# Routing and attention seams: half-row scatters of the last groups, prefilled padding, moved weight splits

### What does this kernel compute?

```python
def _ffn(x):                       # called on a layernorm of x
    xln = _ln(x, ln1_w, ln1_b)
    att_out = sigmoid(xln @ Wr) * (xln @ Wv) @ Wo
    rwkv_state = xln @ Ws
    x = x + att_out
    h = _ln(x, ln2_w, ln2_b)
    confidences = concat([sigmoid(h @ conf_rwkv.T), sigmoid(h @ conf_trans)])
    bids = confidences * capital_shares * sigmoid(h @ w_diff) + h @ W_aff
    winners = argmax(bids)                       # one of 3 experts for each row
    out_rwkv[e] = square(relu(h @ K_rwkv[e])) @ V_rwkv[e]      # e = 0, 1; hidden 1024
    out_trans = h @ W1 * sigmoid(rwkv_state @ W2) @ W3
    return x + (the winner's output) * win_conf / (win_conf + 1e-6)

x = x + 0.5 * _ffn(layernorm(x))
x = x + causal_attention(layernorm(x))
x = x + 0.5 * _ffn(layernorm(x))
```

### What does the change do?

- The last group (7) leaves the general loop of part a and has an order of its own on every engine; group 6's gates and rank come before group 7's.
- Rows of groups 6 and 7 are scattered in halves: the first (z and the token number) once the row's rank is known, the second (residual and gate) after W3. The reads of z for the slots wait for first halves only; group 7's second halves are issued after the first slot's work on GpSimd.
- Padding is no longer scattered: 17 transfers fill the whole table beforehand from a padding array in DRAM, and the first scatter waits for them.
- In the first FFN, the load of V of expert 1 waits for the scatter of group 5, and the splits and the bias of K, V and the attention weights move behind the ranking or into part b.
- At the end of attention, x of the first groups is loaded sooner, and the statistics, normalisation, transposes and low parts of group 0 are moved forward. A drain of GpSimd stands before each slot's store.

```diff
 # sync
+def fill(sp, f, pad, routed, j):
+    sp.dma_start(routed[j * SLOT:(j + 1) * SLOT], pad).then_inc(f["pad"], 16)
 # setup_sync
+    sp.wait_ge(f["x_in"][X_BUFS - 1], 16)
+    for j in range(FILL):
+        fill(sp, f, pad, routed, j)
 # ffn_a_sync
+        if s and g == X_BUFS:
+            for j in range(FILL, NSLOT):
+                fill(sp, f, pad, routed, j)
 # late_sync
+    sp.wait_ge(f["scat"][(NG - 3) % 2], 16 * GT * (NG - 2) // 2)
     sp.dma_start(b.raw_v[1][:].rearrange(flat), v_w[:, 1]).then_inc(s.v, 16)
 # ffn_b_sync
-    sp.wait_ge(f["pad"], 16 * ST)
     for j in range(2):
         sp.dma_start(b.sz[j][:], rg[j][:, :, 0:C]).then_inc(f["s_in"][j], 16)
+    sp.wait_ge(f["late"], 16 * GT * 2)
 # attention_sync
+        fill(sp, f, pad, routed, s)
-        if s == 12:
+        if s == 9:
             sp.wait_ge(a["T"], 2 * QB)
             sp.wait_ge(a["V"], 2 * QB)
+        if s == 12:
             sp.wait_ge(a["S"], chunk_count(12))
-            for g in range(X_BUFS):
...
+        for g in {9: (0, 1), 12: (2, 3)}.get(s, ()):
+            sp.dma_start(b.x[g][:], xg[g]).then_inc(f["x_in"][g], 16)
 # ffn_a_tensor
-    for k in range(NG + 2):
+    for k in range(NG - 1):
...
+    last = NG - 1
+    U(last, 0, 4)
+    W3(last - 2)
+    prefix(last - 2)
+    T2(last - 1)
+    U(last, 4, 5)
+    Wo(last)
+    U(last, 5, 6)
+    bids(last - 1)
+    W1(last - 1, 0, 1)
+    bidT(last - 1)
+    W1(last - 1, 1, 2)
+    prefix(last - 1)
+    T2(last)
+    bids(last)
+    W1(last, 0, 1)
+    bidT(last)
+    W1(last, 1, 2)
+    W3(last - 1, range(0, 2))
+    prefix(last)
+    W3(last - 1, range(2, GT))
+    if s:
+        k_bias(pe, b, s, 0)
+        k_bias(pe, b, s, 1)
+    W3(last)
 # ffn_a_gpsimd
+    def scatter_half(g, h):
+        pool.wait_ge(f["posr"], g + 1)
+        if h:
+            pool.wait_ge(f["rdone"], 2 * g + 2)
+        else:
+            pool.wait_ge(f["z2"], g + 1)
+        for t in range(GT):
+            pool.indirect_dma_start(halves, bass.IndirectOffsetOnAxis(b.posh[g % 2][:, h, t:t + 1].bitcast(U32), 0),
+                                    b.rows[g % 2][:, t, h * HALF:(h + 1) * HALF], None
+                                    ).then_inc(f["late"] if h else f["scat"][g % 2], 16)
 # in scatter
+        if g == 0:
+            pool.wait_ge(f["pad"], 16 * NSLOT)
...
+    rs2(last)
+    for fc in range(CC):
+        lo(last - 1, fc, b.sg[(last - 1) % 2], b.g2T, f["g2hi"], f["g2lo"])
+    scatter_half(last - 1, 0)
+    scatter_half(last, 0)
+    scatter_half(last - 1, 1)
+    return lambda: scatter_half(last, 1)
 # ffn_a_vector
+    rank(last - 2)
+    lo(last - 1, f["hhi"], b.hT, f["hlo"])
+    x2(last)
+    stats2(last)
+    g2(last - 1, 0)
+    bid_sum(last - 1)
+    gates(last - 1)
+    win_first(last - 1)
+    rank(last - 1)
+    g2(last - 1, 1)
+    lo(last, f["hhi"], b.hT, f["hlo"])
+    residual(last - 1)
+    residual(last)
+    bid_sum(last)
+    gates(last)
+    win_first(last)
+    rank(last)
...
+    win_second(last - 1)
+    w3(last - 1)
     if s:
+        split_lo(dve, late, 0, K_ITEMS, s.k_hi, s.k_lo)
+    g2(last, 0)
+    g2(last, 1)
...
 # ffn_b_vector
     slo(0, 0)
     slo(1, 1)
+    if s:
+        dve.wait_ge(s.kb_mm, 2)
+        dve.tensor_copy(b.kbias[:], b.bank(2)[:, 0:2 * HC].rearrange("p (e h) -> p e h", e=2)).then_inc(s.kb, 1)
+        dve.wait_ge(s.kb, 1)
+    kbs(0, 0)
     kbs(1, 1)
+    if s:
+        last_rows()
     sq(0, 0)
+    if s:
+        split_lo(dve, late_plan(b), K_ITEMS, KV_ITEMS, s.k_hi, s.k_lo)
     for j in (1, 2):
         body(j, j % 2, False, 0)
+    if s:
+        split_lo(dve, late_plan(b), KV_ITEMS, LATE, s.k_hi, s.k_lo)
 # ffn_b_gpsimd
     def body(j, p, last):
         hrlo(j, p)
+        pool.drain()
         send(j - 1, 1 - p)
...
         hrlo(0, 0)
+        if last_halves:
+            last_halves()
 # attention_tensor
-        if s == NB + 1:
-            pe.wait_ge(a["ptlo"], pairs_before(NB))
-            transpose_z(pe, b, f, 0)
         if s >= 2:
             output(s - 2)
+        if s == NB:
+            transpose_z(pe, b, f, 0, (0,))
         weigh_some(s - 1, 0, min(1, half))
+        if s == NB:
+            transpose_z(pe, b, f, 0, (1,))
 # attention_scalar
-        if s == NB:
+        if s == NB - 1:
...
             normalize(act, b, f, 0, range(GT))
```

More of the change, by code:

```diff
@@ L34 @@
 ROW = 2 * C + 2
+HALF = C + 1
+FILL = 10
+IDX, RES, GATE = C, slice(C + 1, 2 * C + 1), 2 * C + 1
 BIDS = 8
@@ L60, in apart, with build_kernel @@
         eng.sem_inc(carrier, 1)
-def build_kernel(nc, x, w256, w_st, k_w, v_w, w_qkv, ln, shares, ident, tri, mask, tok, slot_row, out):
+def build_kernel(nc, x, w256, w_st, k_w, v_w, w_qkv, ln, shares, ident, tri, mask, tok, slot_row, pad, out):
     with ExitStack() as ctx:
@@ L130, in build_kernel @@
         b.raw_a = at("raw_attention", 9728, [3 * CC * DK + C])
-        b.hr = [[at(f"hr{i}_{p}", 10752 + 4096 * i + 2048 * k, [HC, SLOT], F32R) for k, p in enumerate(("hi", "lo"))]
-                for i in range(2)]
+        b.hr = [[at(f"hr{i}_{p}", w + 2048 * k, [HC, SLOT], F32R) for k, p in enumerate(("hi", "lo"))]
+                for i, w in enumerate((10752, 0))]
         b.shT = [[at(f"shT{i}_{p}", w + 512 * k, [CC, SLOT], F32R) for k, p in enumerate(("hi", "lo"))]
-                 for i, w in enumerate((18944, 5632))]
+                 for i, w in enumerate((8704, 5632))]
         b.sz = [at(f"slot_z{i}", 19968 + 512 * i, [ST, C]) for i in range(2)]
@@ L173, in build_kernel @@
         b.posi = [sb(f"row_index{i}", [P, GT], I32) for i in range(2)]
-        b.padi = sb("pad_index", [P, ST], I32)
+        b.posh = [sb(f"half_row_index{i}", [P, 2, GT], I32) for i in range(2)]
         b.n1 = sb("n_expert1", [P, 1])
@@ L209, in build_kernel @@
         s.cleared = [*shared.values(), *(one for ring in rings.values() for one in ring)]
-        s.ffn = [dict(shared, **rings, pad=sem(f"f{i}_pad"), scat=[sem(f"f{i}_scattered{k}") for k in range(2)],
+        s.ffn = [dict(shared, **rings, pad=sem(f"f{i}_pad"), late=sem(f"f{i}_late_halves"), scat=[sem(f"f{i}_scattered{k}") for k in range(2)],
                       o_out=[sem(f"f{i}_slot_out{k}") for k in range(2)]) for i in range(2)]
@@ L233, in _ @@
             groups = [one.rearrange("(g t p) c -> g p t c", t=GT, p=P) for one in src]
-            setup_sync(sp, b, s, s.ffn[0], groups[0], (ln, ident, w256, w_st, tri, mask, shares, tok, slot_row))
-            ffn_a_sync(sp, b, s.ffn[0], groups[0])
+            setup_sync(sp, b, s, s.ffn[0], groups[0], (ln, ident, w256, w_st, tri, mask, shares, tok, slot_row), pad, b.routed[0])
+            ffn_a_sync(sp, b, s.ffn[0], groups[0], s, pad, b.routed[0])
             late_sync(sp, b, s, s.ffn[0], k_w, v_w, w_qkv)
@@ L238, in _ @@
             barrier(sp, 1)
-            attention_sync(sp, b, a, s.cleared, s.ffn[1], groups[1])
+            attention_sync(sp, b, a, s.cleared, s.ffn[1], groups[1], pad, b.routed[1])
             ffn_a_sync(sp, b, s.ffn[1], groups[1])
@@ L263, in _ @@
         def _(dve):
-            ffn_a_vector(dve, b, s.ffn[0], s, links[0])
-            ffn_b_vector(dve, b, s.ffn[0])
+            last_rows = ffn_a_vector(dve, b, s.ffn[0], s, links[0])
+            ffn_b_vector(dve, b, s.ffn[0], s, last_rows)
             barrier(dve, 1)
             attention_vector(dve, b, a, s.ffn[1], links[1])
-            ffn_a_vector(dve, b, s.ffn[1], None, links[1])
+            ffn_a_vector(dve, b, s.ffn[1], None, links[1])()
             ffn_b_vector(dve, b, s.ffn[1])
@@ L274, in _ @@
             pool.wait_ge(s.memz, 1)
-            ffn_a_gpsimd(pool, b, s.ffn[0], b.routed[0])
-            ffn_b_gpsimd(pool, b, s.ffn[0], dst[0])
+            last_halves = ffn_a_gpsimd(pool, b, s.ffn[0], b.routed[0])
+            ffn_b_gpsimd(pool, b, s.ffn[0], dst[0], last_halves)
             barrier(pool, 1, True)
@@ L324, with setup_sync @@
 K_ITEMS, KV_ITEMS, LATE = 4, 8, 13
-def setup_sync(sp, b, s, f, xg, given):
+def fill(sp, f, pad, routed, j):
+    sp.dma_start(routed[j * SLOT:(j + 1) * SLOT], pad).then_inc(f["pad"], 16)
+def setup_sync(sp, b, s, f, xg, given, pad, routed):
     ln, ident, w256, w_st, tri, mask, shares, tok, slot_row = given
@@ L362, in column, with k_bias @@
     return mm
-def late_tensor(pe, b, s, f):
+def k_bias(pe, b, s, e):
     pe.wait_ge(s.k, 32)
[L368 to L371, removed]
+    for h in range(HC):
+        mm = column(pe, b.bank(2), e * HC + h, lambda c: b.raw_k[e][:, c], h * P, b.ln[:, 3])
     mm.then_inc(s.kb_mm, 1)
@@ L399, in passes, with ffn_a_sync @@
     return mm
-def ffn_a_sync(sp, b, f, xg):
+def ffn_a_sync(sp, b, f, xg, s=None, pad=None, routed=None):
     for g in range(X_BUFS, NG):
@@ L406, in ffn_a_sync, with transpose_z @@
         sp.dma_start(b.x[g % X_BUFS][:], xg[g]).then_inc(f["x_in"][g % X_BUFS], 16)
-def transpose_z(pe, b, f, g):
+        if s and g == X_BUFS:
+            for j in range(FILL, NSLOT):
+                fill(sp, f, pad, routed, j)
```

(182 more changed lines are left out.)

31 lines of the change are left out of this document (13 added, 18 removed).

### Where does the old version spend its time?

One profiled execution on the slowest core, in us unless ns is written; L12 is line 12 of the kernel. 1 busy time (PEld: TensorE's weight loads), 2 busy tenths in 40 slices (PEclk: granted clock), 3 DMA queues, 4 the chain that ended last, 5 costly groups with the idle time before them and its releaser, 6 DMA issues.

```text
span 1114.7 us, 21265 instructions
## 1 busy us (share of the span) xinstructions
PE 1003.7 (90%) x7042; PEld 922.9 (83%) x7043; DVE 694.4 (62%) x1736; ACT 562.9 (50%) x1180; POOL 489.9 (44%) x537
## 2 busy tenths in 40 slices
PE   9999996799999996789998997899998399999997
PEld 7788885799999996768987786788887299999997
DVE  5788786654555553556765666688877355445553
ACT  5776664164455542245554554666755065444552
POOL 3345534365565564831221001246353456555664
PEclk9999997699999999789999998999999789999999
DMA  4012143301122112200121114021111312112211
GB/s 153 20 58 105 48 147 138 105 30 60 57 60 72 57 58 69 74 20 30 41 74 39 39 39 141 11 70 64 58 76 39 120 52 59 57 47 58 84 57 40
DMA packets 50819, 73.15 MB, mean 66 GB/s; under 512 B 5166, under 2 KB 43440, under 8 KB 50096
## 3 DMA queue, kind: packets, MB, share of 16 engines
q1 hardware_dynamic: 42032, 45.75, 13.8%
q0 software_dynamic: 8704, 26.29, 6.2%
HBM read 41.54 MB, written 31.00 MB: 65 GB/s over the span
## 4 chain that ended last, share of the span: by engine, by line
PE 64%; DVE 15%; DMA 6%; POOL 5%; issue 5%; ACT 4%; POOLq 1%; SPq 0%; DVEq 0%; ACTq 0%
PE banks4to L398 31%; PE bank L398 23%; PE banks4to L1534 4%; DMA slot_z<-routed_rows 3%; DVE out_rows L952 2%; POOL routed_rows L802 2%; PE bank L1103 2%; DVE pT_lo L1774 1%; PE bank L1546 1%; DVE zT_lo L858 1%; DVE gT_lo L869 1%; PE bank L488 1%; POOL attn_x L1856 1%; PE bank L478 1%; ACT pT_hi L1666 1%
## 5 line engine op out<-in xcount | busy, mean ns | idle before, releaser
L1250 DVE TENSOR_TENSOR relu_squared<-relu 128x512 f32<-128x512 f32 x136 | 157.5, 1175 | 100.6 <-ACT relu L1201 66.0
L1308 POOL TENSOR_TENSOR hr_lo<-relu_squared,hr_hi 128x512 fp32r<-128x512 f32 x136 | 186.5, 1382 | 76.3 <-DVE relu_squared L1250 70.5
L1201 ACT ACTIVATE relu<-bank,slot_k_bias 128x256 f32<-128x256 f32 x204 | 84.8, 467 | 185.3 <-PE bank L398 163.0
L398 PE MATMUL banks4to<-v_hi,hr_hi 128*128 128x256 f32 x544 | 155.7, 286 | 3.7 <-DVE slot_out L1259 2.9
L398 PE MATMUL banks4to<-v_hi,hr_lo 128*128 128x256 f32 x544 | 152.5, 280 | 0.0
L398 PE MATMUL banks4to<-v_lo,hr_hi 128*128 128x256 f32 x544 | 152.5, 280 | 0.0
L802 POOL DMA_INDIRECT routed_rows<-out_rows,row_index x64 | 65.9, 1030 | 151.4 <-DVE row_index L940 136.8
L398 PE MATMUL bank<-shT_hi,k_hi 128*128 128x256 f32 x408 | 119.0, 292 | 7.1 <-issue 5.5
L398 PE MATMUL bank<-shT_lo,k_hi 128*128 128x256 f32 x408 | 116.8, 286 | 0.0
L398 PE MATMUL bank<-shT_hi,k_lo 128*128 128x256 f32 x408 | 116.7, 286 | 0.0
L398 PEld LDWEIGHTS banks4to<-v_hi,hr_hi 128*128 128x128 f32 x544 | 102.5, 188 | 8.3 <-issue 8.0
(11 more groups left out here) (260 smaller groups left out, 2989.0 us busy)
## 6 DMA issues: line engine op xcount, KB each, us to landing
slot_row<-routed_rows SPq DMA_DIRECT2D x34, 258.0 KB
slot_z<-routed_rows SPq DMA_DIRECT2D x34, 256.0 KB
attn_x<-x_after_ffn SPq DMA_DIRECT2D x16, 256.0 KB, 2.9
attn_out<-x_after_ffn SPq DMA_DIRECT2D x16, 256.0 KB, 2.7
x_after_attention<-attn_out SPq DMA_DIRECT2D x16, 256.0 KB, 2.1
x_rows<-x_after_attention SPq DMA_DIRECT2D x8, 512.0 KB, 3.8
x_rows<-in_x SPq DMA_DIRECT2D x7, 512.0 KB, 3.9
raw_k<-in_k_w SPq DMA_DIRECT2D x2, 1024.0 KB
```

The costliest lines, as they stand in the source:

```text
L398: mm = pe.matmul(outv, w(pw), m(pm), start=(n_first and k == 0), stop=(n_last and k == 2))
L1201: last = act.activation(b.r[q % 2][:, (h % 2) * SLOT:(h % 2 + 1) * SLOT], b.bank(1 + q)[:, (h % 2) * SLOT:(h % 2 + 1) * SLOT], ACT.Relu, b ...
L1250: dve.tensor_tensor(b.sq[q % 2][:, :], b.r[q % 2][:, :], b.r[q % 2][:, :], ALU.mult).then_inc(f["sq"], 1)
L1308: pool.tensor_tensor(b.hr[p][1][:, 2 * q:2 * q + 2].rearrange("p h n -> p (h n)"), b.sq[q % 2][:, :], b.hr[p][0][:, 2 * q:2 * q + 2].rearr ...
```

### How long did it take before?

| | |
|---|---|
| median of 3 runs | 1113.88 us (1111.66 to 1115.79) |
| profiled execution, its time | 1116.47 us |
| its span | 1114.7 us |
| TensorE busy | 1003.7 us, 90% |
| VectorE busy | 694.4 us, 62% |
| ScalarE busy | 562.9 us, 50% |
| GpSimd busy | 489.9 us, 44% |
| granted TensorE clock, mean | 0.952 |
| DMA packets, bytes | 50819, 73.15 MB |

### What was predicted before the run?

TensorE, busy 1003.7 of 1114.7 us, was taken as the bound, with time to gain only from idle stretches and halved clock at three seams: 1114 - 12 - 14 - 3 + 4 = 1089 us, range 1077 to 1103.

### Did it help?

Faster: a run takes 1.6% less time than it did.

The changed kernel takes 1093.74 us (median of 4 runs, 1092.2 to 1100.13) beside 1112.77 us for the kernel before on the same chip: a ratio of 0.984, with a 95% interval of 0.9805 to 0.9876. That is 19.0 us, 1.7%. The profiled execution took 1092.2 us, its span is 1090.3 us. The two profiled executions lie 24.3 us apart, since that of before (1116.47) lies above its other runs (1111.3 to 1115.79) and that of after is the fastest of its own (1092.2): about 5 us of what the two traces differ by is not the change's.

What follows compares the result with a forecast made beforehand.

Steps and rivals of the forecast that it cites:

- Second FFN, forecast 12 us: Routing-to-experts hand-over of FFN2: gate tail, W3 product and padding leave the last group's path, z read near 879, 12 us saved.
- h's residual: FFN2 hand-over: the last group's h residual, written at 865.4 before the change and forecast near 860 after it.
- First FFN, forecast 14 us: Same path in FFN1, K's splits moved behind the ranking; low parts and last gates still precede free-running slots: 14 us saved.
- The 17 to 18 us that the forecast saw vanish at the read: FFN1 hand-over: 17 to 18 us vanish at the read, of which the forecast counts 14 us.
- End of attention, forecast 3 us: Seam of attention: z of group 0 comes a little earlier and the stretch at clock 0.66 shrinks, 3 us saved.
- Charge of 4 us for fills and drains: Cost of 17 fills of 0.5 MB per FFN, a GpSimd drain per slot and some half-clock stretches: 4 us added.
- The counter-case: FFN1's fills delay scatter and statistics by over 10 us, moved splits starve first slots: about 1121 us; chance of slower 0.04.
- the 29 us given back: Counter-case term: all 29 us of forecast savings at the three seams are lost again.

### Why was the prediction right, and where a step of it missed?

The forecast was 1089 us with a range of 1077 to 1103; measured were 1093.7 us. The direction and the main mechanism held. Of the 25 us that the forecast takes off the kernel before, 19.0 were measured. That the total came out this near is in part luck: the first FFN gave some 10 us less than forecast, and that was partly made up by a second FFN that gave a little more and by a charge of which part does not show.

**Main cause.** The kernel became faster mainly because the last group's z, the rows that the experts read, is scattered and read back before its gate values and W3 product are finished. Where the second FFN's first reads were made to wait for the second half-rows as well, with all the rest of the change kept, the kernel took 1107.6 us: 13.9 of the 19.0 us were lost by that one wait. For the first FFN this was not tried.

**Second FFN, forecast 12 us.** The path was read rightly: gates, scatter of whole rows, padding, and read in a row, all ahead of the first expert matmul. (What the forecast calls h's residual is, in its row, the low parts of h's transposes.) It had the first half-rows landed at 876; the read of z that waits for them went out at 865, with 8.7 us brought along from the stages ahead. Between the first U matmul of that FFN and its first K matmul the trace gains 12.9 us, and a further 2.8 us come behind it, mostly since the first K product no longer starts at half clock (4.57 us for 36 matmuls; 6.67 before, at a granted clock of 0.50 to 0.67). That restart was not in the sum. With 13.9 us measured by taking the early read away, the term was about 2 us too small, which is less than the runs of one kernel differ by. What holds the first K matmul has changed, too: the z rows are no longer the last to arrive, TensorE waits for the low parts of group 7's third-expert input (5.5 us idle) and runs W3 before it transposes the first slot.

**First FFN, forecast 14 us.** This step failed. It named K's and V's low parts and the last gates as all that has to be made before the first slots run freely; 14 us off the 235.8 of the kernel before would start slot 0's V product near 222. It started at 231.4, 4.3 us ahead of the kernel before, although the first K matmuls did move by 16.4 us (221.8 to 205.4). (The 17 to 18 us that the forecast saw vanish at the read are in no row; from the last scatter to the first K product its rows have 16.9.) Two waits hold it. The wait for V's eight parts stands in TensorE's program ahead of slot 1's K product, which doesn't need V, so that 11.3 us pass idle and K's 48 matmuls come after them. And slot 2's z, which is transposed ahead of slot 0's V product, is loaded only after SyncE has seen the second half-rows land at 226; these leave GpSimd only after the first slot's squares. Both could be read beforehand, SyncE's order of waits in the change and TensorE's, which the change left as it was, in the kernel before; the forecast followed neither. With the first wait moved alone the kernel took 1096.1 us, no gain, TensorE then waiting 14.0 us for z; with both taken off it took 1087.7 us, 6.0 us less than the changed kernel, and V started at 223.5, held by V's low parts alone. The forecast of 14 us was thus about that of a kernel without these two waits: 4.3 and 6.0 us make some 10, and 2.5 us more went into the V product at the lower clock.

**End of attention, forecast 3 us.** The net is 3.0 us between attention's first cast and the first U matmul of the second FFN. In the two traces it is a gain later on less a loss in the middle: up to the last cast of transposed rows attention had lost 1.8 us (5.7 us ahead of the kernel before became 3.9), the 100 us from there to the last low parts of attention's output gave 2.9, and the seam behind them 1.9. No run took this part of the change away.

**Charge of 4 us for fills and drains.** It was too high in the first FFN: the sums of group 5 in part a ended at 164.9 before and 165.3 after, so all of the change up to there, its 17 fills among it, lost 0.4 us. In attention each fill goes out ahead of a load of x, which then lands after 4.7 to 4.9 us in place of 3.0. With those fills issued in attention's steps 6 to 12 in place of one behind each step the kernel took 1090.2 us, 3.5 us less, but the intervals of the two overlap and the traces show no such gain over the whole of attention (243.0 us for 243.9), so that their cost stays open. As the Trainium skill says in "DMA: Bandwidth & Descriptors", section "Queues, rings and completion order", SyncE and ScalarE each have one ring on each of the same 16 DMA engines, and on an engine descriptors are consumed in ring order; the later landing of a load behind a fill agrees with it, though no run here tells this order from a mere sharing of the DMA engines. GpSimd's drain in each slot shows no cost: the second FFN's part b from first K to the end took 221.2 us before and 218.4 after, the first K row alone being 2.1 shorter.

**The counter-case** (fills holding back the first scatter, splits starving the first slots, 1121 us) came in part: the first half did not occur (0.4 us), and of the first FFN's 14 us about 10 were taken back, but by the place of the two waits; with these off, V's low parts held TensorE for 3.9 us. Its 1121 us doesn't follow from its own terms either: 1114 with the 29 us given back and the 4 charged make 1118.

### What carries over to other kernels?

When a producer's last tile gates a consumer, split what is written by when it is needed, and let the first reads wait for the early part alone; here this was worth 13.9 us of 1094. Then follow every in-order queue past the point that was freed: a wait placed a few instructions too early, and a load queued behind a wait for something else, held the first product, and removing the first of the two alone brought nothing (1096.1 us), both together 6.0 us. Bulk writes that look free by average DMA load can still hold up the small loads that feed the next step: beside the fills the loads of x landed after 4.7 to 4.9 us in place of 3.0, though what that cost the kernel is not settled here.

### What did the runs show of the hardware?

VectorE and GpSimd, side by side on operations that each read two tiles in SBUF, both took longer. The four operations that make V's low parts took 1.22 us each in the kernel before, and 1.21 to 2.29 us after, 6.76 us in all, beside GpSimd's low parts of the squares, which took up to 2.25 us where they take 1.27 elsewhere in the same stretch. GpSimd's scatter issues under them took 1.78 and 1.94 us, and 0.96 once they were over. V's low parts before, and under them GpSimd's low parts of the squares after (durations in ns, shortest, median and longest):

```profile
L389 DVE SCALAR_TENSOR_TENSOR v_lo<-raw_v,v_hi x4: 1219/1220/1221, 204.7 to 208.1; 128x1024 fp32r<-128x1024 f32 x4
```

```profile
L1443 POOL TENSOR_TENSOR hr_lo<-relu_squared,hr_hi x4: 1270/1589/2245, 210.6 to 215.6; 128x512 fp32r<-128x512 f32 x4
```

In the kernel before scatter issues of 1.96 and 1.93 us ran beside V's low parts too, and these kept their 1.22 us each; which of GpSimd's operations delays which of VectorE's is not told apart here. The Trainium skill says in "SBUF — State Buffer", section "🔬 SBUF: two separate sides", that VectorE and GpSimd share a pair of ports, taken for a whole instruction by whichever came first, and that an operation of VectorE with two inputs in SBUF takes part in this against a GpSimd instruction that reads SBUF; the longer times of the low parts on both engines agree with it.

An idle stretch of TensorE was paid twice here: after 14.0 us idle, with the clock at 0.50 by its end, the next 48 matmuls took 7.89 us in place of 5.72, and after 3.9 us idle, with the clock granted at 0.64 to 0.68 around it, 8.24 us.
